# Moving the store of the residual rows behind the third store of queries in the mixture steps

### Which function is being tuned?

```python
def _moa(x, gate_w, q_w, q_b, k_w, k_b, v_w, v_b, o_w, o_b, rel_table):
    gates = _topk_gates(x @ gate_w, KA)                       # KA = 2 of EA = 8
    q = (jnp.einsum('bsd,edh->bseh', x, q_w) + q_b) * HD ** (-0.5)
    k = x @ k_w + k_b
    v = x @ v_w + v_b
    scores = jnp.einsum('bqeh,bkh->beqk', q, k)
    rel_s = jnp.einsum('bqeh,rh->beqr', q, rel_table)
    scores = scores + jnp.take_along_axis(rel_s, rel_idx[None, None], axis=-1)
    p = jax.nn.softmax(scores, axis=-1)
    ctx = jnp.einsum('beqk,bkh->bqeh', p, v)
    out = jnp.einsum('bqeh,ehd,bqe->bqd', ctx, o_w, gates)
    return out + jnp.einsum('bqe,ed->bqd', gates, o_b)

# _L0_ffn_ref(src):
    xn = _layer_norm(src, ln1_w, ln1_b)
    x = src + _moa(xn, ...)
    return x + _moe_ffn(_layer_norm(x, ln2_w, ln2_b), ...)
# caller:
    h = h + _L0_ffn_ref(_layernorm(h), ...)                   # x + h is the "residual" of the kernel
```

### Which lines change?

In every mixture step SyncE used to wait for the residual, issue its store, and right behind it issue the load of the source rows of pair n + 2. Now it waits for the residual at the same place (from step 1 on), issues the load of source rows, the three stores of queries, and only then the store of the residual. The wait and the load stay where they were. In the last step, which makes no queries, the store goes out alone.

```diff
             def mixture_step(n, par, k):
 
                 ahead2, ahead, now, late = stages(k)
-                if late:
-                    sp.wait_ge(resid_ready, at(sp, n * 1))
-                    sp.dma_start(resid_dram[bass.ds(n * PAIR - PAIR, PAIR), :].rearrange("(c p) d -> p c d", p=TT), resid[:, :, :]).then_inc(stored, 16)
                 if ahead2:
                     b = (n + 2) % 3
+                    if k >= 1:
+                        sp.wait_ge(resid_ready, n)
                     sp.dma_start(hm[:, b], h1_dram[bass.ds(n * PAIR + 2 * PAIR, PAIR), :].rearrange("(c p) d -> p c d", p=TT)).then_inc(hm_in[b], 16)
                 if ahead:
                     for j in range(3):
@@
                         sp.dma_start(rows.rearrange("(p e) h -> p (e h)", e=EA), qst[:, j, :].bitcast(U32)).then_inc(q_out[j], 16)
+                    if late:
+                        sp.wait_ge(resid_ready, at(sp, n * 1))
+                        sp.dma_start(resid_dram[bass.ds(n * PAIR - PAIR, PAIR), :].rearrange("(c p) d -> p c d", p=TT), resid[:, :, :]).then_inc(stored, 16)
                     if now:
                         wait_all(sp, (oh_turned, n + 2), (masks_in, n * 16 + 16))
@@
                     sp.dma_start(masks[:].rearrange("p c e q -> p (c e q)"), onehot_dram[:].partition_broadcast(128)).then_inc(masks_in, 16)
+
+                elif late:
+                    sp.wait_ge(resid_ready, n)
+                    sp.dma_start(resid_dram[bass.ds(n * PAIR - PAIR, PAIR), :].rearrange("(c p) d -> p c d", p=TT), resid[:, :, :]).then_inc(stored, 16)
```

### What does the profiler show before the change?

One profiled execution on the slowest core, in us unless ns is written; L12 is line 12 of the kernel. 1 busy time (PEld: TensorE's weight loads), 2 busy tenths in 40 slices (PEclk: granted clock), 3 DMA queues, 4 the chain that ended last, 5 costly groups with the idle time before them and its releaser, 6 DMA issues.

```text
span 3247.8 us, 62261 instructions
## 1 busy us (share of the span) xinstructions
PE 2729.8 (84%) x21021; PEld 1902.8 (59%) x21021; DVE 2344.1 (72%) x5883; ACT 1638.2 (50%) x5659; POOL 763.7 (24%) x871
## 2 busy tenths in 40 slices
PE   3759999999999999859999999999999998799600
PEld 2435666666666666536666666666666666677500
DVE  3538888888888888826777777777777776666544
ACT  2328778777877778713444444444444442355300
POOL 0000000000000000012333333333333332376500
PEclk9869999999999999979999999999999998799855
DMA  7110110001100110034454444444444443466676
GB/s 200 44 33 14 29 37 27 27 26 35 31 27 27 29 37 27 18 115 128 144 153 138 145 141 148 145 146 147 145 147 145 140 148 110 121 201 186 195 246 221
DMA packets 240581, 342.77 MB, mean 106 GB/s; under 512 B 34439, under 2 KB 207346, under 8 KB 235914
## 3 DMA queue, kind: packets, MB, share of 16 engines
q1 hardware_dynamic: 210058, 278.98, 28.8%
q0 software_dynamic: 27072, 57.96, 5.7%
q10 hardware_dynamic: 3136, 1.84, 0.3%
HBM read 182.61 MB, written 160.25 MB: 106 GB/s over the span
## 4 chain that ended last, share of the span: by engine, by line
PE 31%; DVE 9%; DMA 8%; issue 4%; POOL 1%; ACT 1%; SPq 0%; POOLq 0%; DVEq 0%
PE wide L1860 7%; PE bank_p L1867 3%; DMA out<-arena 3%; PE bank_c L1867 3%; PE wide L1907 2%; DMA expert_queries<-arena 2%; PE bank_p L2036 2%; PE bank_c L2036 2%; PE wide L1896 2%; DVE arena L1333 2%; DVE arena L1434 1%; DMA arena<-token_rows 1%; DMA arena<-expert_queries,qidx 1%; DVE arena L1432 1%; DVE arena L1431 1%
## 5 line engine op out<-in xcount | busy, mean ns | idle before, releaser
L872 ACT ACTIVATE arena<-arena 128x165 f32<-128x165 f32 x1536 | 646.1, 425 | 125.0 <-DVE arena L1241 125.0
L1235 DVE TENSOR_TENSOR arena<-wide,decay 128x990 f32<-128x990 f32 x256 | 302.9, 1183 | 102.8 <-PE wide L1707 102.8
L1860 PE MATMUL wide<-ow,arena 128*110 128x256 f32 x1536 | 347.6, 383 | 8.4 <-DVE arena L1434 7.0
L1860 PEld LDWEIGHTS wide<-ow,arena 128*110 128x110 f32 x1536 | 264.7, 176 | 79.6 <-DVE arena L1434 20.0
L1241 DVE TENSOR_REDUCE arena<-arena 128x6 f32<-128x990 f32 x256 | 300.4, 1173 | 0.1
L720 POOL COPY arena<-arena 128x192 f32<-128x192 f32 x128 | 41.0, 351 | 1077.2 <-DVE arena L1257 1077.2
L872 ACT ACTIVATION_READ_ACCUMULATOR arena<-arena 128x1 f32 x1536 | 291.8, 190 | 0.0
L770 POOL DMA_INDIRECT arena<-expert_queries,qidx x192 | 200.2, 1043 | 129.2 <-DMA expert_queries<-arena 77.9
L1252 DVE COPY arena<-bank_h 128x384 f32<-128x384 f32 (+1 forms) x384 | 210.1, 547 | 2.0 <-PE bank_h L1729 1.8
L747 POOL DMA_INDIRECT routed_rows<-xnf,rows_u x192 | 192.4, 1002 | 61.8 <-issue 56.1
L791 POOL DMA_INDIRECT token_rows<-arena x180 | 176.7, 982 | 93.9 <-issue 54.8
(11 more groups left out here) (265 smaller groups left out, 6211.5 us busy)
## 6 DMA issues: line engine op xcount, KB each, us to landing
expert_queries<-arena SPq DMA_DIRECT2D x96, 440.0 KB
masks<-onehot_rows SPq DMA_DIRECT2D x32, 1320.0 KB, 8.1
rel_span<-arena SPq DMA_DIRECT2D x64, 493.5 KB, 3.9
arena<-routed_rows SPq DMA_DIRECT2D x180, 128.5 KB
arena<-token_rows SPq DMA_DIRECT2D x64, 330.0 KB
h_rows<-arena SPq DMA_DIRECT2D x32, 330.0 KB
arena<-h_rows SPq DMA_DIRECT2D x32, 330.0 KB
arena<-rel_span SPq DMA_DIRECT2D x128, 82.5 KB
```

What stands on the lines that cost most here:

```text
L872: last = nc.scalar.activation(row, row, ACT.Exp, bias=lmax[:, place, 3 * (j % 2) + s:3 * (j % 2) + s + 1], scale=1.0, accum_out=sums[:, s, ...
L1235: nc.vector.tensor_tensor(lsc[:, place].rearrange("p s (h k) -> p h s k", h=2), both, same, ALU.mult).then_inc(ls_taken, 1)
L1860: i = mm(ACC[j // 2][0:TT, (j % 2) * D:(j % 2 + 1) * D], lhs(j), rhs, start=seq_start and j != 1, stop=last_, skip_group_check=True)
```

### How fast was the old version?

| | |
|---|---|
| time, median of 3 runs | 3250.62 us (3248.1 to 3254.92) |
| the profiled execution's own time | 3249.57 us |
| its span | 3247.8 us |
| mean granted TensorE clock | 0.935 of full speed |
| busy: PE / DVE / ACT / POOL | 84% / 72% / 50% / 24% |
| hardware queue of the direct DMAs (q1) | 278.98 MB, 28.8% of 16 engines |
| software queue of the indirect DMAs (q0) | 57.96 MB, 5.7% of 16 engines |
| mixture steps: load of source rows, first to last issue | 1399.2 to 2651.4 us |

### Faster or slower?

Change in run time: +1.3%.

| | before | after |
|---|---|---|
| time, median | 3252.77 us (4 runs, 3248.1 to 3257.0) | 3295.81 us (4 runs, 3289.3 to 3299.28) |
| ratio | | 1.0126, 95% interval 1.0109 to 1.0143 |
| profiled execution, its own time / span | 3249.57 / 3247.8 us | 3294.6 / 3292.8 us |
| mean granted TensorE clock | 0.935 | 0.931 |
| TensorE's waits for gathered queries, 1520 to 2684.5 us | 6.0 us in 14 waits | 38.4 us in 25 waits |

The kernel became slower by 1.26%. All of it lies in the mixture steps. In the profiled executions VectorE's first and last making of the residual stand at 1504.6 and 2772.0 us before and at 1502.6 and 2818.1 us after, so 31 steps took 1267.4 us and now take 1315.5 us, 48.1 us more.

What follows compares the result with a forecast made beforehand. TensorE was taken to set the pace in the mixture steps, meeting a chain of query transfers once per step. Shorter waits gave 3250.6 - 3.5 = 3247 us; the prediction was 3247.5 us, range 3240 to 3256 us.

Steps and rivals of the forecast that it cites:

- the lead expected for the first gather: In each mixture step, 330 KB less traffic before the first two query stores starts the first gather an estimated 1 us earlier.
- the counter-case: The residual's packets delay gathers or third store; TensorE waits 0.5 us longer in 31 steps: 3266 us; slower by over 0.2%: 0.21.
- TensorE waits only 6.0 us for gathered queries, so little can change: Over 29 mixture steps TensorE waited 6.0 us, 14 times; half to two thirds of that going gains 3 to 4 us.

### Why was the prediction wrong?

It forecast next to no change (3247.5 us, 3240 to 3256, from a gain of 3 to 4 us); the kernel took 3295.81 us, 1.26% more. Two steps failed: the lead expected for the first gather wasn't there, and the price of a late third store of queries, which the sum put at nothing and the counter-case at 0.5 us per step, was 1.6 us and more in each step that had to pay it.

**The main cause.** In each step the queries go to DRAM in three stores, and GpSimd gathers the chosen ones back in six transfers, of which the fifth and sixth wait for the third store. With the store of the residual right behind that third store, the fifth gather starts 0.43 us later: on average 19.34 us after the residual is ready, where it was 18.91 us before. That is small, but it carries the gather across a border. At about that moment VectorE multiplies the results of the attention with the expert masks, in an instruction of 1.53 us with both inputs in SBUF. A fifth gather that GpSimd starts ahead of that instruction or up to 0.04 us after it takes 0.94 to 0.95 us; one that starts 0.05 us or more after it is held up and ends 2.35 to 2.36 us after the instruction's start, wherever it began. Such long fifth gathers rose from 1 to 19 of 28 steps, and in each TensorE, which transposes what was gathered, stands idle some 1.85 us.

Three runs bear this out. With the change kept and only the first two products fed from PSUM, the fifth gather came just as late (19.32 us), but none was long, and the kernel took 3248.32 us, a ratio of 0.9997 (0.9982 to 1.0013). In the kernel before, with only the fifth gather delayed by a clearing of some 1.1 us and the store where it had been, 21 of 28 fifth gathers were held up and the kernel took 3295.36 us, ratio 1.0151 (1.0128 to 1.0174). And the small store of the one-hot expert rows, which in the changed kernel is issued 0.76 us after the product's start, isn't the cause: with it held back until the gathers had landed, 18 of 28 were still long and the time was 3285.96 us.

The Trainium skill, page "SBUF — State Buffer", section "Who interferes with whom", says that a VectorE instruction with two SBUF inputs contends with a GpSimd instruction that reads SBUF, and that one with at most one SBUF input outside the two-port modes does not. The traces agree, for a gather reads its row numbers from SBUF: the long gathers of the changed kernel took 1.9 to 2.3 us beside two SBUF inputs, and all took 0.94 to 0.95 us with one in PSUM. The same section infers that a `tensor_tensor` leaves DMAs issued by GpSimd alone; the held-up gathers here say otherwise, and the measurement decides.

**Step: less traffic in front brings the first gather forward by 1 us.** Wrong. The first gather starts at 13.59 us after the residual is ready, where it was 13.56 before. The error was to take the transfers in front as a backlog that still stood when the queries were stored. Two stretches of each trace, the 5 us from the readiness of the residual and the 9 us behind them (last two columns: busy share of the transfer engines, GB/s; first the kernel before, then the changed one):

```profile
2036.84:2041.84 5.00, 5.00 (x15) 2.29 (x16) 4.00 (x9) 3.70 (x15) 4.17 (x6) 1.00 0.61 169
2041.84:2050.84 9.00, 8.02 (x35) 4.26 (x33) 7.80 (x37) 3.70 (x9) 4.94 (x6) 1.00 0.54 159
```

```profile
2016.11:2021.11 5.00, 5.00 (x15) 2.29 (x16) 4.00 (x9) 3.71 (x15) 4.17 (x6) 1.00 0.35 110
2021.11:2030.11 9.00, 8.02 (x35) 4.26 (x33) 7.80 (x37) 3.69 (x9) 5.17 (x6) 1.00 0.52 153
```

The first 5 us moved 845 KB before (169 times 5) and 550 KB after. The difference, 295 KB, is most of the residual's 330 KB: that much had gone through by about the time when the first store of queries was issued, 4.71 us in, and the first gather waits for the second store. Of its 2.20 us of idle time, too, only part was spent waiting for that store: the store, issued at 2044.99, landed 4.42 us later, at 2049.41, and the gather started 0.94 us later. With the residual's store moved to the end of the step, away from everything, the first gather stood at 13.55 us and the time at 3251.52 us, ratio 0.9994 (0.9977 to 1.0012). There was nothing to gain.

**Step: TensorE waits only 6.0 us for gathered queries, so little can change.** As a bound on the gain this holds. As a measure of what the place is worth in both directions it misled: a small wait of TensorE says that the chain is just in time, and here the fifth gather stood 0.3 us from a cliff (it started at 2055.74, the product at 2056.02). That could be read ahead: in the one long step of the kernel before, the gather started 0.26 us behind the product, took 2.09 us, and that step took 42.18 us where the median is 40.64. The sixth gathers showed it in nearly every step: 24 of 28 took 1.13 to 1.85 us and not 0.94.

```profile
1892.28 1.53 DVE L1431 TENSOR_TENSOR arena<-arena,masks 128x1320 f32<-128x1320 f32 x1 [2.00 <-ACT arena L990]
1892.54 2.09 POOL L770 DMA_INDIRECT arena<-expert_queries,qidx  x1 [1.36 <-DMA expert_queries<-arena]
...
1896.24 0.52 PE L1889 MATMUL bank_h<-ident,arena 128*128 128x128 f32 x3 [1.80 <-DMA arena<-expert_queries,qidx]
```

**The way to the other side was named, but too small and with too little chance.** The prediction's counter-case, given a chance of 0.21 as part of "slower by over 0.2%", was that the residual delays the gathers or the third store by 0.5 us per step, worth 15 us, 3266 us. The fifth gather did come 0.43 us later. The term that was mis-sized is what a step pays for it: not the delay itself but 1.6 us in a step with a long gather, since the gather is held up by VectorE's product, and up to 2.7 us more where the clock falls behind TensorE's idle time. The residual beside the gathers, taken alone (its store held until the third store of queries had landed), raised TensorE's waits from 6.0 to 21.2 us, the 0.5 us per step of the counter-case, and cost 0.18% of the time (3258.13 us).

**Where 48 us come from.** By the profiled executions the mixture steps took 48.1 us more. A long step without a dip of the clock takes 42.2 to 42.3 us, 1.6 us more than the median step before (40.64); 18 more such steps give 29 us. But 11 of the 19 long steps take more than that: seven took 43.1 to 43.5 us and four 44.7 to 45.2 us, and the granted clock of TensorE dips in them right behind its idle time. Two long steps of the changed kernel, from TensorE's first transpose behind the wait, some 7 us each (third column from the end: granted clock):

```profile
1953.15:1959.98 6.83, 6.83 (x27) 5.48 (x27) 1.28 (x3) 1.50 (x4) 0.00 (x0) 0.54 0.04 10
...
2039.33:2046.11 6.78, 6.78 (x40) 5.47 (x41) 3.37 (x7) 3.42 (x7) 0.00 (x0) 1.00 0.25 83
```

TensorE had idled for 1.84 us ahead of the first stretch and for 1.90 us ahead of the second. The first ran almost wholly at the lower level (1.2 GHz, of 2.4), and its step took 44.92 us; the second ran at full clock, and its step took 42.27 us. Seven steps with 1.0 us and four with 2.7 us more give 18 us, and 29 + 18 = 47 us stand against 48.1 measured. Which idle times lead to a dip and which don't is not settled by these runs.

**What stays open.** That the residual right behind the third store makes the gather late was shown by the fifth gather's start (18.93 us with the residual held until the third store had landed, 19.34 us without); whether its packets delay the third store by sharing the queue or the engines wasn't tried. Why a gather that begins up to 0.04 us after the product escapes, and what part of the gather is held up, no run shows.

### What carries over to other kernels?

Before a transfer is moved away from a place, see whether it is still under way when the next one is issued: compare the bytes that the stretch moved with the bytes issued in it. Where a chain of transfers ends at a gather by GpSimd, look at how its starts lie against long VectorE instructions with two SBUF inputs, step by step and not by means: a few tenths of a microsecond can cost the whole length of such an instruction. If they lie close, feed one input from PSUM where it is still there: it took nothing from VectorE here (1.53 us either way) and gave back all of the loss by the median time (3248.32 us), and 42 of 48 us in the mixture steps of the profiled execution.

### What did the runs show of the hardware that was not expected?

- A fifth gather (an indirect transfer that GpSimd starts) that begins at least 0.05 us after a VectorE product with two SBUF inputs (128x1320, 1.53 us) ends 2.35 to 2.36 us after the product's start, whether it began 0.05 or 1.22 us after it. One that is already running is not stopped: with a start ahead of the product or up to 0.04 us after it, it took 0.94 to 0.95 us.
- The sixth gather, started behind a stalled fifth one while the second product ran, took 1.14 us and ended (2039.07) 2.35 us after that product's start (2036.72): it was held up by the rest of that product only.
- One and the same idle time of TensorE, 1.8 to 1.9 us at the same place of a step, was followed by a granted clock of 1.00, of 0.76 or of 0.51 to 0.57 over the next 7 us, so that long steps took 42.2, 43.3 or 45.0 us on average.
